# The recurrence of a hybrid layer stack: state sums by accumulating transposes, additions by identity products in PSUM, one drive moved from GpSimd to VectorE

## The chip, the cores and the metric

The kernel runs on one NeuronCore of a Trainium2 chip. The metric is the device time in microseconds of one execution; three executions of the kernel before gave 1309.19, 1311.18 and 1311.8 us, a median of 1311.18. All data are fp32. Engines are named as the profile names them: PE (TensorE), DVE (VectorE), ACT (ScalarE), POOL (GpSimd), SP (the queue that issues DMAs).

## What is computed

The input is 32 sequences of 256 tokens with 128 features. Four layers follow, each added to the residual x after a layer norm: linear attention, a feed-forward layer, the recurrence (a selective state space layer), and the feed-forward layer again. Only the recurrence is touched. Cut to what matters:

```python
xc, z = split(xz)                               # xz = layernorm(x) @ W_in, 256 channels each
xc = silu(causal_conv(xc, conv_w, 4 taps) + conv_b)
B_ssm = (xc @ W_xproj)[..., 16:]                # 16 states
delta = softplus(xc @ W_dt + b_dt)
dx = delta * xc
# for every token t, channel d, state n:
s = exp(delta * A) * s + dx * B_t
y = sum_n(s * B_t) + Dp * xc
x = x + (y * silu(z)) @ W_out
```

## The kernel before

**Units.** The work is cut into 16 units of two sequences, 512 tokens. The residual x lies in SBUF for the whole kernel, tokens on the partitions (`x_res`). The recurrence (`mamba_layer`) works with channels on the partitions, in two halves h of 128 channels, and with tokens in the free dimension.

**Steps.** A unit has 16 steps k: half h = k // 8, and two of the 16 states at a time (GS = 2). In one step

- ACT's `exps` computes the decays exp(delta * a) of two states into PSUM, two buffers deep (L1149);
- a *drive* computes dx * B into `states`, eight buffers deep. POOL does it for the k in POOL_DRIVES (L864), DVE for the others, from a copy of dx in PSUM (L913);
- DVE *scans*: s = decay * s + drive along the tokens (L923);
- POOL *reads out*: states * B, in place (L870);
- PE *reduces*: it adds the two products to the bank `ps_y` by products with the identity, 512 columns each (L1018, shown by the profile as L970). The first reduce of a half adds the skip term with `d_diag` (L1015).

After eight steps DVE takes the sum: `take_y` multiplies `ps_y` by silu(z) (L931). When both halves are taken, PE projects with `w_out` into `bank_b` and DVE adds the residual (`add_out`, L936).

**What feeds a unit.** During the steps of unit u the other inputs are made ready. For unit u + 2: the layer norm (DVE, POOL, ACT), its transposes, z and the convolution by four taps (PE, L970) with copies by ACT. For unit u + 1: `silu` on ACT (with two loads of function tables), B (`take_b`), and the softplus. The softplus of half h goes dt_matrix (PE into bank_b or bank_a), then on ACT Abs, Relu (in place in the bank), Exp, Ln(1 + .) into `dt_ln1p` (`softplus_dt`, L1130 to L1135), then DVE adds bank and `dt_ln1p` (`take_delta`, L905). POOL multiplies delta by xc (`take_dx`, L857), ACT copies one half of dx into PSUM (`copy_dx`, L1140).

**Order.** Each engine's order is written by hand in its `body(u, ph, first, last)`, as a list of "at step k do this". Semaphores alone tie the engines together, and each queue is strictly in order. Reduces trail the scans by two steps (LAG = 2). PE's banks `bank_a` and `bank_b` are shared in turn by the transposes, z, the convolution, B, the softplus products and the projection. SP saves B to DRAM and spreads it over the partitions.

## Time and profile before

| what | value |
|---|---|
| median of three executions | 1311.18 us |
| the profiled execution, its own time | 1311.65 us |
| its span | 1309.9 us |
| mean granted TensorE clock | 0.955 |
| busy: PE | 1121.7 us, 86% |
| busy: DVE | 1178.5 us, 90% |
| busy: POOL | 1151.3 us, 88% |
| busy: ACT | 772.7 us, 59% |
| first scan to end of last scan of the recurrence | 367.0 to 1230.2 us |

The span is what the profiler saw of the program; the time of the execution holds 1.7 us more around it. Busy time is the union of an engine's instructions. PE's is modelled from pipelined matmuls, so rows of start times say more than it does. An fp32 matmul leaves two records of MATMUL in the trace, an fp32 transpose one. The profile's granted clock is a share of full speed: 1.00 is 2.4 GHz, 0.50 is 1.2 GHz.

### The profile page before, as it was taken

How to read it: one execution, taken by the hardware profiler on the slowest of the kernel's cores; microseconds unless marked ns; L12 is line 12 of the kernel's file. 1: busy time of each engine (PE TensorE's matmuls, PEld its weight loads, DVE VectorE, ACT ScalarE, POOL GpSimd, SP SyncE). 2: the span in 40 equal slices, each digit the busy share in tenths (PEclk: the TensorE clock that was granted, in tenths of full speed). 3: DMA queues.
4: the chain of work that ended last, by engine and by line, in shares of the span. 5: the costliest groups of instructions: out<-in, count | busy, mean ns of one | idle time of the engine just before them, and what ended most of it. 6: DMA issues, size and time to landing. Idle time of an engine off the chain costs nothing. (4 is left out here: it accounts for less than half of the span.)

```text
span 1309.9 us, 14848 instructions
## 1 busy us (share of the span) xinstructions
PE 1121.7 (86%) x3680; PEld 592.4 (45%) x3680; DVE 1178.5 (90%) x1467; ACT 772.7 (59%) x1365; POOL 1151.3 (88%) x819
## 2 busy tenths in 40 slices
PE   5899999779688898988889889888888988987688
PEld 3676666657233343343333334334333333432366
DVE  4999999879289999999999999999999999899788
ACT  3544444377575756757566575765756657554295
POOL 5888878688189999999999999999999999999796
PEclk9999999979889998989989999998998999989989
DMA  5000000000040303113031130311303113030002
GB/s 179 1 1 0 0 0 0 1 1 2 33 188 39 129 0 130 77 54 130 1 129 77 54 129 0 129 69 62 130 0 129 74 56 129 1 129 0 1 33 97
DMA packets 14816, 78.37 MB, mean 60 GB/s; under 512 B 2848, under 2 KB 3616, under 8 KB 6432
## 3 DMA queue, kind: packets, MB, share of 16 engines
q1 hardware_dynamic: 14752, 77.70, 14.9%
q14 instruction: 47, 0.39, 0.1%
q8 instruction: 17, 0.28, 0.1%
HBM read 72.98 MB, written 4.72 MB: 59 GB/s over the span
## 5 line engine op out<-in xcount | busy, mean ns | idle before, releaser
L870 POOL TENSOR_TENSOR mamba_states<-mamba_states,mamba_b_all 128x1024 f32<-128x1024 f32 x256 | 597.9, 2362 | 31.8 <-DVE mamba_states L923 31.8
L923 DVE TENSOR_TENSOR_SCAN mamba_states<-mamba_decay,mamba_states 128x1024 f32<-128x1024 f32 x256 | 577.2, 2275 | 17.9 <-ACT mamba_decay L1149 17.9
L970 PE MATMUL mamba_ps_y<-mamba_states,ident 128*128 128x512 f32 x1024 | 498.6, 617 | 40.4 <-POOL mamba_states L870 40.3
L1149 ACT ACTIVATE mamba_decay<-mamba_delta,mamba_a_neg 128x510 f32<-128x510 f32 x512 | 331.1, 680 | 201.8 <-DVE mamba_states L923 199.4
L970 PEld LDWEIGHTS mamba_ps_y<-mamba_states,ident 128*128 128x128 f32 x1024 | 193.4, 196 | 304.9 <-issue 213.5
L913 DVE TENSOR_TENSOR mamba_states<-mamba_ps_dx,mamba_b_all 128x1024 f32<-128x1024 f32 x176 | 211.8, 1204 | 11.3 <-ACT mamba_ps_dx L1140 10.9
L864 POOL TENSOR_TENSOR mamba_states<-mamba_dx,mamba_b_all 128x1024 f32<-128x1024 f32 x80 | 188.9, 2361 | 0.2
L625 PE MATMUL att_ps_sum<-att_kv,att_triangle 128*128 128x288 f32 x512 | 142.5, 411 | 18.1 <-POOL att_kv L495 17.3
L495 POOL TENSOR_TENSOR att_kv<-att_qk,att_v_one 128x1152 f32<-128x1152 f32 x64 | 137.8, 2174 | 8.9 <-DVE att_qk L538 7.6
L625 PEld LDWEIGHTS att_ps_sum<-att_kv,att_triangle 128*128 128x128 f32 x512 | 91.6, 191 | 49.7 <-POOL att_kv L495 21.7
L970 PE MATMUL mamba_ps_y<-mamba_xc,mamba_d_diag 128*128 128x512 f32 x64 | 45.4, 798 | 70.4 <-DVE mamba_y_gated L931 70.4
L556 DVE TENSOR_REDUCE att_num_den<-att_prod 128x144 f32<-128x1152 f32 x64 | 91.0, 1422 | 12.4 <-ACT att_prod L719 11.2
L547 DVE TENSOR_TENSOR att_prod<-att_ps_sum,att_qk 128x576 f32<-128x576 f32 x128 | 94.3, 737 | 5.7 <-PE att_ps_sum L625 5.6
L377 ACT ACTIVATE ffn_xn<-x_res,ffn_shift,ffn_rstd 128x128 f32<-128x128 f32 x128 | 52.7, 483 | 29.9 <-POOL ffn_shift L247 29.9
L970 PE MATMUL mamba_bank_b<-mamba_xt,mamba_w_tap 128*128 128x512 f32 x128 | 59.8, 591 | 0.0
L970 PE MATMUL mamba_ps_t<-mamba_xt,mamba_w_tap 128*128 128x512 f32 x128 | 57.9, 594 | 0.0
L857 POOL TENSOR_TENSOR mamba_dx<-mamba_delta,mamba_xc 128x1024 f32<-128x1024 f32 x16 | 37.6, 2348 | 21.9 <-DVE mamba_delta L905 21.9
L158 ACT ACTIVATE att_xn<-x_res,att_shift,att_rstd 128x128 f32 (+1 forms) x64 | 26.3, 482 | 49.7 <-POOL att_shift L149 49.7
L510 POOL TENSOR_TENSOR att_att<-att_num_den,att_inv_den 128x256 f32<-128x256 f32 x32 | 20.2, 632 | 40.0 <-DVE att_inv_den L562 40.0
L970 PEld LDWEIGHTS mamba_ps_y<-mamba_xc,mamba_d_diag 128*128 128x128 f32 x64 | 11.6, 226 | 96.6 <-DVE mamba_y_gated L931 96.1
L613 PE MATMUL att_ps_qkv<-w_qkv,att_xt 128*128 128x384 f32 x128 | 49.4, 511 | 3.1 <-DVE att_qk L538 2.4
L1096 ACT COPY mamba_xt<-mamba_ps_t 128x512 f32<-128x512 f32 x16 | 9.4, 587 | 69.5 <-PE mamba_ps_t L167 69.5
(125 smaller groups left out, 1536.3 us busy)
## 6 DMA issues: line engine op xcount, KB each, us to landing
mamba_b_all<-b_rows SPq DMA_DIRECT2D x64, 1024.0 KB, 7.6
out_x<-x_res SPq DMA_DIRECT2D x16, 256.0 KB, 2.0
x_res<-in_x SPq DMA_DIRECT2D x1, 3584.0 KB, 13.2
x_res<-in_x SPq DMA_DIRECT2D x1, 512.0 KB, 3.6
conv_w<-in_conv_w SPq DMA_DIRECT2D x1, 512.0 KB, 4.7
b_rows<-mamba_b_t SPq DMA_DIRECT2D x16, 32.0 KB, 1.6
w_in<-in_W_in SPq DMA_DIRECT2D x1, 256.0 KB, 10.3
w_dt<-in_W_dt SPq DMA_DIRECT2D x1, 256.0 KB, 10.1
```

Source lines behind the costliest of these rows:

```text
L377: op = nc.scalar.activation(xn[:, u % 2, j * P:(j + 1) * P], unit(u, j * P, (j + 1) * P), ACT.Identity, bias=shift[:, u % NR, j:j + 1], sc ...
L495: nc.gpsimd.tensor_tensor(kv[:, s, t], k.broadcast_to([P, H, HE, HD]), v.broadcast_to([P, H, HE, HD]), ALU.mult).then_inc(kv_ready, 1)
L547: nc.vector.tensor_tensor(out, sums, q.unsqueeze(3).broadcast_to([P, NBK, HB, HE, HD]), ALU.mult).then_inc(prod_ready, 1)
L556: nc.vector.tensor_reduce(num_den[:, t], prod[:, t, :, :, 0:HD + t], AX_X, ALU.add).then_inc(reduced, 1)
L613: op = nc.tensor.matmul(ps_qkv[:, t, 0:3 * D], xt[:, par, j * P:(j + 1) * P], w_qkv[:], start=True, stop=True)
L625: op = nc.tensor.matmul(ps_sum[:, n % 2, b, 0:BC], triangle[:], kv[:, s, t, h:h + HB].rearrange("p h e d -> p (h e d)"), start=True, stop= ...
L864: nc.gpsimd.tensor_tensor(states[:, k % NSC], dx[:, ph % 2, h, :].unsqueeze(1).broadcast_to([P, GS, UC]), b_all[:, ph % 2, GS * j:GS * (j ...
L870: nc.gpsimd.tensor_tensor(states[:, k % NSC], states[:, k % NSC], b_all[:, ph % 2, GS * j:GS * (j + 1), :], ALU.mult).then_inc(read_out, 1)
L913: nc.vector.tensor_tensor(states[:, k % NSC], ps_dx[:].unsqueeze(1).broadcast_to([P, GS, UC]), b_all[:, ph % 2, GS * j:GS * (j + 1), :], A ...
L923: nc.vector.tensor_tensor_scan(flat, decay[:, k % ND].rearrange("p n s t -> p (n s t)"), flat, 0.0, ALU.mult, ALU.add).then_inc(scanned, 1)
L970: return nc.tensor.matmul(out, lhsT, rhs, start=start, stop=stop)
L1149: op = nc.scalar.activation(decay[:, k % ND, g, :, 1:SEQ], seqs(delta[:, ph % 2, h, :])[:, :, 1:SEQ], ACT.Exp, scale=a_neg[:, h, n:n + 1])
```

## The change

It changes the recurrence in six places.

1. POOL_DRIVES loses k = 4; DVE does that drive.
2. The sum over the states is formed token-major. Each `reduce` issues for each of its two states four PE transposes of 128 x 128 that accumulate in `ps_y`, in place of one identity product of 512 columns. The skip term, z (`z_matrix`) and so silu(z) and `y_gated` are token-major too, each in four products of 128 columns.
3. For the projection y has to be channel-major: `turn_y` transposes `y_gated` on PE into bank_b or bank_a, and ACT copies it into `y_t` (`copy_y`).
4. The softplus sum: PE adds `dt_ln1p` to the bank by an identity product (`sum_delta`), ACT copies the bank into `delta` (`copy_delta`). DVE's `take_delta` is gone.
5. The residual: `project_out` first puts `x_res` into bank_b by an identity product, the projection accumulates on it, and ACT writes the bank to `x_res` (`copy_out`). DVE's `add_out` is gone.
6. `y_gated` has one buffer in place of two.

```diff
-    POOL_DRIVES = (0, 4, 7, 8, 15)
+    POOL_DRIVES = (0, 7, 8, 15)
...
-            def take_delta(u, ph, h):
-                bank = (bank_b, bank_a)[h]
-                dve.wait_ge(dt_ln, DI * u + h + 1)
-                nc.vector.tensor_tensor(delta[:, ph % 2, h, :], bank[:], dt_ln1p[:, h, :],
-                                        ALU.add).then_inc(delta_ready, 1)
...
-                after(dve, out_ready, u - 1)
-                nc.vector.tensor_tensor(y_gated[:, ph % 2, h, :], ps_y[:], z_gate[:, ph, h, :],
+                after(dve, y_turned, DI * (u - 1) + h + 1)
+                nc.vector.tensor_tensor(y_gated[:, h, :], ps_y[:], z_gate[:, ph, h, :],
...
-            def add_out(u):
-                dve.wait_ge(out_ready, u + 1)
-                nc.vector.tensor_tensor(unit_cols(x_res, u), bank_b[:], unit_cols(x_res, u),
-                                        ALU.add).then_inc(x_ready, 1)
...
-                mm(seqs(bank[:]), w_in[:, (DI + h) * P:(DI + h + 1) * P], xt[:, :, TAPS - 1:TAPS - 1 + SEQ],
-                   True, True).then_inc(sem, 1)
+                for j in range(TU):
+                    t0 = TAPS - 1 + j * P % SEQ
+                    op = mm(bank[:, j * P:(j + 1) * P], xt[:, j * P // SEQ, t0:t0 + P],
+                            w_in[:, (DI + h) * P:(DI + h + 1) * P], True, True)
+                op.then_inc(sem, 1)
...
+            def sum_delta(u, h):
+
+                bank = (bank_b, bank_a)[h]
+                pe.wait_ge(dt_ln, DI * u + h + 1)
+                nc.tensor.matmul(bank[:], consts["ident"][:], dt_ln1p[:, h, :], start=False, stop=True,
+                                 skip_group_check=True).then_inc(delta_summed, 1)
...
-                    mm(ps_y[:], d_diag[:, h, :], xc[:, ph % 2, h, :], True, False)
+                    for t in range(TU):
+                        nc.tensor.matmul(ps_y[:, t * P:(t + 1) * P], xc[:, ph % 2, h, t * P:(t + 1) * P],
+                                         d_diag[:, h, :], start=t == 0, stop=False, skip_group_check=True)
                 pe.wait_ge(read_out, u * NI + k + 1)
                 for g in range(GS):
-                    op = mm(ps_y[:], consts["ident"][:], states[:, k % NSC, g, :], False, j == NJ - 1 and g == GS - 1)
+                    for t in range(TU):
+                        op = nc.tensor.matmul(ps_y[:, t * P:(t + 1) * P], states[:, k % NSC, g, t * P:(t + 1) * P],
+                                              consts["ident"][:], start=False, stop=j == NJ - 1 and g == GS - 1,
+                                              is_transpose=True, skip_group_check=True)
                 op.then_inc(reduced, 1)
...
+            def turn_y(u, h, last=False):
+
+                bank = (bank_b, bank_a)[h]
+                pe.wait_ge(y_taken, DI * u + h + 1)
+                if h == 0:
+                    after(pe, x_ready, u)
+                elif not last:
+                    pe.wait_ge(b_t_ready, u + 3)
+                for t in range(TU):
+                    op = nc.tensor.transpose(bank[:, t * P:(t + 1) * P], y_gated[:, h, t * P:(t + 1) * P],
+                                             consts["ident"][:])
+                op.then_inc(y_turned, 1)
...
+                pe.wait_ge(y_copied, DI * (u + 1))
                 pe.wait_ge(delta_ready, DI * NU if last else DI * (u + 2) + 1)
+                nc.tensor.matmul(bank_b[:], consts["ident"][:], unit_cols(x_res, u), start=True, stop=False,
+                                 skip_group_check=True)
...
+            def copy_delta(u, ph, h):
+
+                bank = (bank_b, bank_a)[h]
+                act.wait_ge(delta_summed, DI * u + h + 1)
+                nc.scalar.copy(delta[:, ph % 2, h, :], bank[:]).then_inc(delta_ready, 1)
+
+            def copy_out(u):
+                nc.scalar.activation(unit_cols(x_res, u), bank_b[:], ACT.Identity).then_inc(x_ready, 1)
...
+            def copy_y(u, h):
+                bank = (bank_b, bank_a)[h]
+                act.wait_ge(y_turned, DI * u + h + 1)
+                after(act, out_ready, u)
+                nc.scalar.copy(y_t[:, h, :], bank[:]).then_inc(y_copied, 1)
```

The orders by step, which the rows below show at work: `sum_delta(u + 1, h)` stands on PE at the head of steps 7 and 9, ahead of their reduce; `turn_y(u - 1, 1)` on PE and `copy_y(u - 1, 1)` on ACT in step 5, ahead of `copy_dx`; `turn_y(u, 0)` and `copy_y(u, 0)` in step 12; `copy_delta` on ACT in steps 7 and 9; `copy_out(u - 1)` in step 11, whose wait for the projection stands ahead of that step's decays; the second z copy moves from step 13 to 14, the second z product from 12 to 13.

**PE, a middle unit, from the reduce of k = 0 to that of k = 6.** `mamba_ps_t` is bank_a; a row of x2 with `mamba_states` is one reduce. Before:

```order
L970 MATMUL mamba_ps_y<-mamba_xc,mamba_d_diag 128x512
L970 MATMUL mamba_ps_y<-mamba_states,ident 128x512 x4
L970 MATMUL mamba_ps_t<-mamba_xc,w_b 16x512 x2
L970 MATMUL mamba_ps_y<-mamba_states,ident 128x512 x2
L970 MATMUL mamba_bank_b<-mamba_xc,w_dt 128x512 x2
L970 MATMUL mamba_ps_y<-mamba_states,ident 128x512 x4
L970 MATMUL mamba_ps_t<-mamba_xc,w_dt 128x512 x2
L970 MATMUL mamba_ps_y<-mamba_states,ident 128x512 x4
L970 MATMUL mamba_bank_b<-w_out,mamba_y_gated 128x128 x8
```

Now, where x8 with `mamba_states` is one reduce:

```order
L1009 MATMUL mamba_ps_y<-mamba_d_diag,mamba_xc 128x128 x4
L1014 MATMUL mamba_ps_y<-ident,mamba_states 128x128 x16
L952 MATMUL mamba_ps_t<-mamba_xc,w_b 16x512 x2
L1014 MATMUL mamba_ps_y<-ident,mamba_states 128x128 x8
L952 MATMUL mamba_bank_b<-mamba_xc,w_dt 128x512 x2
L1014 MATMUL mamba_ps_y<-ident,mamba_states 128x128 x8
L1028 MATMUL mamba_ps_t<-ident,mamba_y_gated 128x128 x4
L1014 MATMUL mamba_ps_y<-ident,mamba_states 128x128 x8
L952 MATMUL mamba_ps_t<-mamba_xc,w_dt 128x512 x2
L1001 MATMUL mamba_bank_b<-mamba_dt_ln1p,ident 128x512
L1014 MATMUL mamba_ps_y<-ident,mamba_states 128x128 x16
L1035 MATMUL mamba_bank_b<-x_res,ident 128x512
```

The transposes of y have come between the reduces of k = 3 and k = 4, the first delta sum ahead of the reduce of k = 5, and the residual product ahead of the projection.

**ACT, the same unit, steps 4 to 7.** `mamba_decay` rows are `exps`, two instructions a step. Before:

```order
L1123 COPY mamba_b_t<-mamba_ps_t 16x512
L1149 ACTIVATE mamba_decay<-mamba_delta,mamba_a_neg 128x2x255 x2
L1140 COPY mamba_ps_dx<-mamba_dx 128x512
L1149 ACTIVATE mamba_decay<-mamba_delta,mamba_a_neg 128x2x255 x2
L1130 ACTIVATE mamba_dt_ln1p<-mamba_bank_b,b_dt 128x512
L1132 ACTIVATE mamba_bank_b<-mamba_bank_b,b_dt 128x512
L1133 ACTIVATE mamba_dt_ln1p<-mamba_dt_ln1p 128x512
L1135 ACTIVATE mamba_dt_ln1p<-mamba_dt_ln1p 128x512
L1149 ACTIVATE mamba_decay<-mamba_delta,mamba_a_neg 128x2x255 x4
```

Now:

```order
L1146 COPY mamba_b_t<-mamba_ps_t 16x512
L1187 ACTIVATE mamba_decay<-mamba_delta,mamba_a_neg 128x2x255 x2
L1178 COPY mamba_y_t<-mamba_ps_t 128x512
L1172 COPY mamba_ps_dx<-mamba_dx 128x512
L1187 ACTIVATE mamba_decay<-mamba_delta,mamba_a_neg 128x2x255 x2
L1153 ACTIVATE mamba_dt_ln1p<-mamba_bank_b,b_dt 128x512
L1155 ACTIVATE mamba_bank_b<-mamba_bank_b,b_dt 128x512
L1156 ACTIVATE mamba_dt_ln1p<-mamba_dt_ln1p 128x512
L1158 ACTIVATE mamba_dt_ln1p<-mamba_dt_ln1p 128x512
L1187 ACTIVATE mamba_decay<-mamba_delta,mamba_a_neg 128x2x255 x2
L1164 COPY mamba_delta<-mamba_bank_b 128x512
L1187 ACTIVATE mamba_decay<-mamba_delta,mamba_a_neg 128x2x255 x2
```

The copy of y stands ahead of the copy of dx and of the decays of k = 7, and the copy of delta between the decays of k = 8 and those of k = 9.

## Rows read from the trace of the kernel before

**Rows 1.** Windows of the layer: its first 15 units; one unit; the next unit. Columns in the first line.

```profile
core 0: us, PE busy (x) PEld busy (x) DVE busy (x) ACT busy (x) POOL busy (x), PEclk, DMA share, GB/s
367.00:1183.20 816.20, 716.16 (x1768) 309.45 (x1767) 774.69 (x605) 520.64 (x822) 781.30 (x385) 0.96 0.20 79
638.10:695.20 57.10, 52.05 (x128) 22.59 (x127) 52.01 (x42) 34.89 (x56) 55.34 (x28) 0.94 0.19 75
695.20:747.40 52.20, 43.73 (x114) 18.87 (x113) 51.69 (x42) 34.78 (x56) 49.71 (x26) 1.00 0.20 81
```

**Rows 2.** Who waited for whom, first 15 units: total us, times, longest.

```profile
POOL mamba_states L870 <- DVE mamba_states L923: 31.8, 26, 2.1
DVE mamba_states L923 <- ACT mamba_decay L1149: 17.9, 25, 1.6
DVE mamba_y_gated L931 <- PE mamba_ps_y L970: 14.8, 7, 2.4
DVE mamba_states L913 <- ACT mamba_ps_dx L1140: 7.8, 9, 0.9
PE mamba_ps_y L970 <- DVE mamba_y_gated L931: 67.7, 29, 4.5
```

**Rows 3.** Timeline of DVE, one unit: start, busy, line, operation.

```profile
709.59 6.65 DVE L923 TENSOR_TENSOR_SCAN mamba_states<-mamba_decay,mamba_states 128x1024 f32<-128x1024 f32 x3 [0.38 <-ACT mamba_decay L1149]
...
719.47 0.66 DVE L905 TENSOR_TENSOR mamba_delta<-mamba_bank_b,mamba_dt_ln1p 128x512 f32<-128x512 f32 x1
720.05 1.21 DVE L913 TENSOR_TENSOR mamba_states<-mamba_ps_dx,mamba_b_all 128x1024 f32<-128x1024 f32 x1
721.18 2.28 DVE L923 TENSOR_TENSOR_SCAN mamba_states<-mamba_decay,mamba_states 128x1024 f32<-128x1024 f32 x1
```

**Rows 4.** Timeline of POOL, same unit, steps 2 to 9.

```profile
710.76 2.35 POOL L870 TENSOR_TENSOR mamba_states<-mamba_states,mamba_b_all 128x1024 f32<-128x1024 f32 x1
...
715.39 13.94 POOL L870 TENSOR_TENSOR mamba_states<-mamba_states,mamba_b_all 128x1024 f32<-128x1024 f32 x6
```

**Rows 5.** Timeline of PE, same unit, steps 8 to 11.

```profile
724.77 1.95 PE L970 MATMUL mamba_bank_b<-w_out,mamba_y_gated 128*128 128x128 f32 x16
726.55 1.88 PE L970 MATMUL mamba_ps_y<-mamba_states,ident 128*128 128x512 f32 x4
731.91 1.13 PE L970 MATMUL mamba_ps_y<-mamba_xc,mamba_d_diag 128*128 128x512 f32 x2 [3.48 <-DVE mamba_y_gated L931]
732.88 1.88 PE L970 MATMUL mamba_ps_y<-mamba_states,ident 128*128 128x512 f32 x4
734.59 0.60 PE L167 MATMUL mamba_ps_t<-ident,mamba_xn 128*128 128x128 f32 x4
735.03 1.88 PE L970 MATMUL mamba_ps_y<-mamba_states,ident 128*128 128x512 f32 x4
```

**Rows 6.** Windows around one stretch at the lower granted clock.

```profile
457.20:464.00 6.80, 6.18 (x11) 2.97 (x12) 6.80 (x5) 0.72 (x2) 6.80 (x4) 0.50 0.00 0
464.00:467.40 3.40, 3.40 (x9) 1.50 (x9) 1.81 (x2) 2.43 (x5) 3.40 (x2) 1.00 0.00 0
```

**Rows 7.** Timeline of PE in that stretch.

```profile
459.69 3.62 PE L970 MATMUL mamba_ps_y<-mamba_states,ident 128*128 128x512 f32 x4
463.10 1.04 PE L167 MATMUL mamba_ps_t<-ident,mamba_xn 128*128 128x128 f32 x4
463.96 1.91 PE L970 MATMUL mamba_ps_y<-mamba_states,ident 128*128 128x512 f32 x4
```

**Rows 8.** Timelines of ACT and DVE behind another such stretch.

```profile
682.95 0.59 ACT L1096 COPY mamba_xt<-mamba_ps_t 128x512 f32<-128x512 f32 x1 [5.96 <-PE mamba_ps_t L167]
...
684.86 2.29 DVE L923 TENSOR_TENSOR_SCAN mamba_states<-mamba_decay,mamba_states 128x1024 f32<-128x1024 f32 x1 [1.38 <-ACT mamba_decay L1149]
```

**Rows 9.** Timeline of DVE at the layer's end.

```profile
1235.86 0.69 DVE L931 TENSOR_TENSOR mamba_y_gated<-mamba_ps_y,mamba_z_gate 128x512 f32<-128x512 f32 x1 [5.68 <-PE mamba_ps_y L970]
...
1238.71 0.69 DVE L936 TENSOR_TENSOR x_res<-mamba_bank_b,x_res 128x512 f32<-128x512 f32 x1 [2.16 <-PE mamba_bank_b L970]
```

More of the change, by code:

```diff
@@ L955, in body @@
                         front.vector_stats(dve, u + 2)
-                    if k == 7 and not last:
-                        take_delta(u + 1, (ph + 1) % 4, 0)
-                    if k == 9 and not last:
-                        take_delta(u + 1, (ph + 1) % 4, 1)
-                    if k == 10 and not first:
-                        add_out(u - 1)
             over_units(dve, body, 4)
             take_y(NU - 1, (NU - 1) % 4, 1)
-            add_out(NU - 1)
         @block.tensor
@@ L1006, in dt_matrix @@
                     pe.wait_ge(b_t_ready, u + 1)
+                    after(pe, y_copied, DI * (u - 1))
                 for i in range(DI):
@@ L1039, in _ @@
             dt_matrix(0, 0, 1)
+            sum_delta(0, 0)
+            sum_delta(0, 1)
             transpose(1)
@@ L1048, in body @@
                 for k in range(NI):
+                    if k == 7 and not last:
+                        sum_delta(u + 1, 0)
+                    if k == 9 and not last:
+                        sum_delta(u + 1, 1)
                     if k >= LAG:
@@ L1058, in body @@
                         dt_matrix(u + 1, (ph + 1) % 4, 0)
+                    if k == 5 and not first:
+                        turn_y(u - 1, 1, last)
                     if k == 6 and not last:
@@ L1061, in body @@
                     if k == 8 and not first:
-                        project_out(u - 1, (ph + 3) % 4, last)
+                        project_out(u - 1, last)
                     if k == 10 and is_unit(u + 2):
@@ L1066, in body @@
                         z_matrix(u + 2, 0)
-                    if k == 12 and is_unit(u + 2):
+                    if k == 12:
+                        turn_y(u, 0)
+                    if k == 13 and is_unit(u + 2):
                         z_matrix(u + 2, 1)
@@ L1076, in _ @@
                 reduce(NU - 1, (NU - 1) % 4, k)
-            pe.wait_ge(x_ready, NU - 1)
-            project_out(NU - 1, (NU - 1) % 4, True)
+            turn_y(NU - 1, 1, True)
+            project_out(NU - 1, True)
         @block.scalar
@@ L1128, in softplus_dt @@
                 act.wait_ge(ready, u + 1)
-                after(act, delta_ready, DI * (u - 1) + h + 1)
+                after(act, delta_summed, DI * (u - 1) + h + 1)
                 nc.scalar.activation(dt_ln1p[:, h, :], bank[:], ACT.Abs, bias=b_dt[:, h:h + 1]).then_inc(dt_abs, 1)
@@ L1169, in body @@
                 for k in range(NI):
+                    if k == 11 and not first:
+                        act.wait_ge(out_ready, u)
                     if k + 1 < NI:
@@ L1175, in body @@
                         silu(u + 1, (ph + 1) % 4)
+                    if k == 5 and not first:
+                        copy_y(u - 1, 1)
+                    if k == 12:
+                        copy_y(u, 0)
                     if k == 5:
                         copy_dx(u, ph, 1)
+                    if k == 7 and not last:
+                        copy_delta(u + 1, (ph + 1) % 4, 0)
+                    if k == 9 and not last:
+                        copy_delta(u + 1, (ph + 1) % 4, 1)
+                    if k == 11 and not first:
+                        copy_out(u - 1)
                     if k == 9 and is_unit(u + 2):
@@ L1183, in body @@
                         copy_z(u + 2, (ph + 2) % 4, 0)
-                    if k == 13 and is_unit(u + 2):
+                    if k == 14 and is_unit(u + 2):
                         copy_z(u + 2, (ph + 2) % 4, 1)
@@ L1197, in _ @@
             over_units(act, body, 4)
+            copy_y(NU - 1, 1)
+            act.wait_ge(out_ready, NU)
+            copy_out(NU - 1)
 def load_later_weights(sp, ffn_w, mamba_w, d):
```

23 lines of the change are left out of this document (12 added, 11 removed).

## The prediction

> **What bounds the kernel now.** I read first the windows of the recurrence: 15 units from the first scan of the layer to the first scan of the last unit take 816.2 us, 54.41 us each [rows 1]. Over them DVE is busy 774.69 us, 51.65 us a unit, and POOL 781.30 us, 52.09 us a unit [rows 1]. Two engines are almost full, and each lacks 2 to 3 us a unit. PE shows 716.16 us, 47.7 us a unit, ACT 34.7.
>
> Second, the waits. DVE's three add up: 17.9 for a decay from ACT, 14.8 for PE's sum at the gate product, 7.8 for dx in PSUM, 40.5 us in all, 2.7 us a unit [rows 2]. 51.65 + 2.7 gives the 54.4. POOL waits 31.8 us for scans, 2.1 a unit, so 52.09 + 2.1 gives nearly the same [rows 2]. DVE's chain of scans sets the pace, POOL follows with no room.
>
> Third, where DVE's waits come from. Units are not alike: one takes 57.1 us at a mean clock of 0.94, the next 52.2 at 1.00 [rows 1]. The long one holds about 6.8 us at the lower granted clock, as another pocket of the layer shows it at 0.50, which is 1.2 of 2.4 GHz [rows 6]. Such a pocket follows PE's idle time ahead of the skip term, 3.48 us for the gate product in one unit [rows 5], 67.7 us in 29 waits in all [rows 2]. At 0.50 four matmul records start 3.41 us apart instead of 1.71, and four transposes take 0.86 instead of 0.44 [rows 5, 7]. ACT then waits 5.96 us for PE's transposes, the decays behind that copy in its queue come late, and DVE stands 1.38 us [rows 8].
>
> **The change, part by part.** I call what DVE does for one k a step; starts of successive rows, or a row of several divided by their number, give what an instruction costs its queue.
>
> DVE. A delta addition costs 720.05 - 719.47 = 0.58 us, a drive 1.13, a scan 6.65/3 = 2.20 with its small overlap [rows 3]. Two delta additions and one residual addition of the same shape go: -1.74. The drive k = 4 comes from POOL: +1.13. DVE's work becomes 51.65 - 0.61 = 51.04 us.
>
> POOL. A read costs 13.9/6 = 2.32 us, and a read and a drive together 715.39 - 710.76 = 4.63, so a drive as much [rows 4]. POOL's work becomes 52.09 - 2.32 = 49.8 us. It loses its place beside DVE.
>
> PE. An fp32 matmul of 512 columns leaves two records of 0.43 us, 0.86 us together; four transposes of 128 columns leave four records of 0.11, 0.44 us together; eight 128-column matmuls (sixteen records) take 1.78 us [rows 5]. Each of 32 states a unit goes from one matmul to four transposes: 32 x (0.86 - 0.44) = -13.4 us. The skip term and z, each twice a unit, now go in four pieces at 8 x 0.111 = 0.89 for 0.86: +0.1 in all. New are the two delta sums (2 x 0.86), the residual by identity (0.86) and eight transposes of y (0.88): +3.5. Counted from the records, PE now has 100 of 0.428 us, four transposes and the projection, 45.0 us a unit; it goes to 35.2. Those 9.9 us buy nothing by themselves; they take the backlog away that turned a pocket of low clock into waits.
>
> ACT. Five copies of 512 columns out of PSUM at 0.59 [rows 8]: +2.9 us, to 37.6 of some 52. That has room as a sum. As an order it is the weak point: `copy_y(u-1, 1)` now stands in step 5 ahead of `copy_dx` and of the exponentials for k = 7. It waits for PE's `turn_y`, which stands behind `reduce(u, 3)`, which waits for POOL's read of k = 3. That read ends at 710.76 + 2.35 = 713.1 [rows 4], while the scan of k = 5 starts at 709.59 + 2.20 = 711.8 [rows 3]. With POOL a drive lighter I put its end about 1 us into step 5, the turned y at 2.6, the two copies done at 3.8, the exponentials at 5.1. DVE wants them after two scans and a drive, 2 x 2.20 + 1.13 = 5.5. It fits by 0.4 us at the full clock and misses by 1 to 2.5 us at the lower one. `copy_y(u, 0)` in step 12 stands in the same way ahead of the decays for k = 14. `sum_delta` puts a wait for ACT's logarithm at the head of PE's queue, with a reduce behind it; that reduce waits for POOL's read anyway, which I cost at nothing while POOL's lag covers it, else 0.9.
> What gets easier: step 2 had no DVE drive beside ACT's silu and two table loads; it has one now, 1.13 us more cover. And each k is reduced in 0.88 us instead of 1.71, so PE's sums reach the gate products sooner.
>
> How much of DVE's 2.7 us of waits is left? Below by nothing: 0.2. Above by what they are now, 2.7, or by one long unit's excess in every unit, 57.1 - 52.2 = 4.9. PE now stands idle more, before both gate products, so I expect a pocket in nearly every unit instead of every second one, but each costs less, since PE has 16 us a unit to catch up in. I take 1.6, nearer the middle because the two effects pull against each other. Unit: 51.04 + 1.6 = 52.6 us, 1.8 less than 54.41; 15 units: -27.
>
> Ends. At the start the two deltas go DVE 0.66 to PE 0.86 plus copy 0.59: +0.8. At the end from the last gate product to the residual there were 2.85 us [rows 9]; there are now transposes 0.44, a copy 0.59, the residual and projection 2.64, a copy 0.59, with three handoffs of about 0.2: near 5.0, less 0.8 for the last reduce: +1.3. The last unit loses one POOL drive and gains one on DVE: -0.5. Sum: -27 + 0.8 + 1.3 - 0.5 = -25.4. The profiled execution took 1311.65 us (span 1309.9), 0.5 above the median 1311.18. That gives **1286 us**.
>
> **A rule against it.** In the stretch at 0.50, four transposes stood among the last work before the clock came back to 1.00 [rows 6, 7]. So transposes did not keep it down there, with matmuls around them; a stretch of hardly anything but transposes is not in the rows.
> The Trainium skill (TensorE: Matmul & The Clock Gate, Part 4: PE-mode transpose) says that the full clock does not engage for transpose mode, since it does not count as busy in the same way. By that rule most of PE's work here would run at the lower clock and the time would be that of the second rival; the stretch above speaks mildly against it.
>
> **Rivals.** (1) *The waits go altogether.* PE is never late, DVE waits 0.2: unit 51.2, 15 x -3.2 + 2 = 1266 us. For it: 10 us of PE work gone. Against: the 0.4 us margin at step 5.
> (2) *PE's clock stays low where it transposes, and PE becomes the bound.* Transposes are 128 x 0.11 + 0.88 + 0.44 = 15.4 us of PE's 35.2; at twice that the work is 50.6 us, and the waits at the gate products, 67.7/15 = 4.5 us a unit [rows 2], cannot be filled: 55.1 us, 0.7 over 54.41, so 1311.65 + 10 + 2 = 1324 us. It decides for slower once more than 54.4 - 4.5 - 35.2 = 14.7 us of PE's work a unit are doubled.
> (3) *The handoffs ACT to PE to ACT eat it.* Every unit loses 1 to 2.5 us at step 5 and as much at step 12: waits 2.7 to 3.5, unit 53.7 to 54.5, near 1306 us, at worst no change.
> (4) *The transposing sum is not cheaper*, since it accumulates. Then PE stays at 48.6 us and waits remain as now or grow: 51.04 + 3.0, about 1308. The transposes in the rows do not accumulate; nothing else differs.
>
> **How the numbers follow.** Forecast 0.50 (1275 to 1297); (1) 0.18; (3) 0.16; (2) 0.12; (4) 0.04. Faster by over 0.2% (2.6 us, about what a measurement can tell here): 0.50 + 0.18, 0.11 of (3), 0.02 of (4) = 0.81. Within: 0.04 of (3), 0.01 of (4) = 0.05. Slower: (2) and the rest, 0.14. The range leaves out (2) and the tails of (1) and (3): 1262 to 1308. SP's queue and its DMAs are as before, and nothing on them is moved.
>
> **What would show it.** Scans of successive units 52 to 53 us apart; DVE busy near 51 us a unit, POOL near 49.8; DVE's waits for PE's sum gone, those for decays 1 to 2 us a unit, in steps 6 to 8 and 14; PE near 35 us a unit where the clock is full; four transposes of states 0.44 us apart. It is wrong if units stay above 54, if PE's records run at twice their time for most of a unit, or if POOL rather than DVE is without idle time.

## The result and the profile after

The changed kernel takes 1304.47 us (median of 6, 1302.36 to 1305.37), the kernel before in the same comparison 1310.57 us: a ratio of 0.9949, 95% interval 0.9937 to 0.9962. It is faster by 6 us, where 25 were forecast. The time lies in the range, but 18 us above the point, and the gain is a quarter of the forecast one.

The windows of the recurrence, as in [rows 1]: first the 15 units from the first scan of the layer to the first scan of the last unit, then two single units.

```profile
core 0: us, PE busy (x) PEld busy (x) DVE busy (x) ACT busy (x) POOL busy (x), PEclk, DMA share, GB/s
369.50:1172.30 802.80, 610.65 (x3274) 438.36 (x3273) 766.21 (x577) 554.99 (x895) 747.99 (x369) 0.91 0.20 80
688.80:741.90 53.10, 40.82 (x221) 29.70 (x220) 51.16 (x40) 36.97 (x61) 49.27 (x26) 0.91 0.20 81
741.90:795.50 53.60, 41.43 (x231) 28.96 (x230) 50.97 (x41) 37.29 (x61) 51.66 (x27) 0.96 0.20 80
```

A unit takes 802.8/15 = 53.52 us instead of 54.41. DVE is busy 51.08 us of it, POOL 49.87, ACT 37.0; the forecast had 51.04, 49.8 and 37.6. PE is busy 40.7 us, and the mean granted clock fell from 0.96 to 0.91. DVE's idle time is 53.52 - 51.08 = 2.4 us a unit, against 2.7 before [rows 2] and 1.6 in the forecast. The waits over the same window, total us, times, longest:

```profile
PE mamba_ps_y L1014 <- POOL mamba_states L872: 101.6, 46, 4.6
...
PE mamba_ps_y L1009 <- DVE mamba_y_gated L927: 82.4, 29, 4.9
POOL mamba_states L872 <- DVE mamba_states L919: 51.9, 50, 2.9
...
DVE mamba_states L909 <- ACT mamba_ps_dx L1172: 18.1, 17, 2.8
DVE mamba_states L919 <- ACT mamba_decay L1187: 17.0, 26, 2.0
```

DVE's wait for PE's sum is gone (it was 14.8 us). Its wait for dx in PSUM (L909, now the drive) has grown from 7.8 to 18.1 us; the wait for decays (L919, now the scan) stands at 17.0 against 17.9. By step, DVE's 35.9 us of gaps lie: 13.7 at step 15 (dx), 9.9 at step 14 (decays), 5.0 at step 7, 7.1 at steps 8 to 10.

How a unit comes to the wait at step 14, on ACT, steps 12 to 14 (start, busy, line, operation, idle before it and what ended it):

```profile
732.57 0.58 ACT L1178 COPY mamba_y_t<-mamba_bank_b 128x512 f32<-128x512 f32 x1 [1.36 <-PE mamba_bank_b L1028]
733.05 0.59 ACT L1125 COPY mamba_z_gate<-mamba_ps_t 128x512 f32<-128x512 f32 x1
733.53 2.53 ACT L1187 ACTIVATE mamba_decay<-mamba_delta,mamba_a_neg 128x510 f32<-128x510 f32 x4
736.20 0.58 ACT L1125 COPY mamba_z_gate<-mamba_bank_b 128x512 f32<-128x512 f32 x1
736.68 0.60 ACT L1172 COPY mamba_ps_dx<-mamba_dx 128x512 f32<-128x512 f32 x1
```

on DVE, steps 14 and 15,

```profile
734.96 2.29 DVE L919 TENSOR_TENSOR_SCAN mamba_states<-mamba_decay,mamba_states 128x1024 f32<-128x1024 f32 x1 [0.90 <-ACT mamba_decay L1187]
737.49 1.23 DVE L909 TENSOR_TENSOR mamba_states<-mamba_ps_dx,mamba_b_all 128x1024 f32<-128x1024 f32 x1 [0.24 <-ACT mamba_ps_dx L1172]
```

and on PE, steps 12 to 14:

```profile
731.06 1.04 PE L1014 MATMUL mamba_ps_y<-ident,mamba_states 128*128 128x128 f32 x8
731.93 0.60 PE L1028 MATMUL mamba_bank_b<-ident,mamba_y_gated 128*128 128x128 f32 x4
734.12 1.09 PE L1014 MATMUL mamba_ps_y<-ident,mamba_states 128*128 128x128 f32 x8 [1.59 <-POOL mamba_states L872]
735.05 1.06 PE L952 MATMUL mamba_bank_b<-w_in,mamba_xt 128*128 128x128 f32 x8
738.74 1.83 PE L1014 MATMUL mamba_ps_y<-ident,mamba_states 128*128 128x128 f32 x8 [2.64 <-POOL mamba_states L872]
```

Read from the end. DVE's drive at 737.49 waits for `copy_dx` (ACT 736.68), here only 0.24 us. That copy is the last of a row of things on ACT: the second z copy at 736.20, two steps' decays at 733.53, the first z copy at 733.05 and the copy of y at 732.57, which had waited 1.36 us for PE's transposes of y (731.93). The decays behind that copy are what the scan at 734.96 waited 0.90 us for. Seven of the 15 units have such a wait of 0.7 to 0.9 us at step 14, two have one of 1.9 and 2.0.

The 13.7 us at step 15 lie elsewhere: five units, with waits of 1.75 to 2.84 us, make 12.0 of them. One of the five, rows of POOL, PE, ACT and DVE:

```profile
834.56 2.37 POOL L859 TENSOR_TENSOR mamba_dx<-mamba_delta,mamba_xc 128x1024 f32<-128x1024 f32 x1
...
839.20 2.35 POOL L872 TENSOR_TENSOR mamba_states<-mamba_states,mamba_b_all 128x1024 f32<-128x1024 f32 x1
...
841.61 1.97 PE L1014 MATMUL mamba_ps_y<-ident,mamba_states 128*128 128x128 f32 x8 [3.19 <-POOL mamba_states L872]
843.37 1.71 PE L952 MATMUL mamba_bank_b<-w_in,mamba_xt 128*128 128x128 f32 x8
...
845.17 0.58 ACT L1125 COPY mamba_z_gate<-mamba_bank_b 128x512 f32<-128x512 f32 x1 [2.28 <-PE mamba_bank_b L952]
845.66 0.60 ACT L1172 COPY mamba_ps_dx<-mamba_dx 128x512 f32<-128x512 f32 x1
...
846.47 1.22 DVE L909 TENSOR_TENSOR mamba_states<-mamba_ps_dx,mamba_b_all 128x1024 f32<-128x1024 f32 x1 [2.72 <-ACT mamba_ps_dx L1172]
```

POOL's read ends at 841.55; PE, which had waited 3.19 us for it, starts the reduce, and behind that the second z product. ACT waits 2.28 us for the product with the second z copy, and the copy of dx stands behind it. dx itself had been ready since 836.9, where POOL's product of delta and xc ended. So the input was there, and the copy waited for its place in the queue. The lower clock has a part in it: in all five units it begins within 1.2 us of the start of step 14's scan (here PE's eight records at 841.61 and at 843.37 take 1.97 and 1.71 us for 1.04 and 1.06), which is some 1.5 us of the 2.72, an estimate from these rows.

The first unit's PE rows show the pace too: at 738.74 eight transposes take 1.83 us where those of 731.06 take 1.04. That is the lower clock, 0.50. At the layer's end it stands again, and the granted clock is 0.50 from 1227.20 to 1230.40:

```profile
1224.66 0.69 DVE L927 TENSOR_TENSOR mamba_y_gated<-mamba_ps_y,mamba_z_gate 128x512 f32<-128x512 f32 x1 [4.87 <-PE mamba_ps_y L1014]
...
1227.20 2.08 PE L1035 MATMUL mamba_bank_b<-x_res,ident 128*128 128x512 f32 x2 [0.68 <-ACT mamba_y_t L1178]
...
1229.07 2.61 PE L1039 MATMUL mamba_bank_b<-w_out,mamba_y_t 128*128 128x128 f32 x16
...
1231.71 0.60 ACT L1167 ACTIVATE x_res<-mamba_bank_b 128x512 f32<-128x512 f32 x1 [4.57 <-PE mamba_bank_b L1039]
```

The residual and the projection take 1229.07 - 1227.20 = 1.87 us and 2.6 us, for 0.86 and 1.78 in the forecast. From the start of the gate product to the start of `copy_out` it is 7.05 us, where there were 2.85 and the forecast had near 5.0. In e3_early_dx, one of the kernels below, the end is the same work and the clock was 1.00 there:

```profile
1212.65 0.69 DVE L927 TENSOR_TENSOR mamba_y_gated<-mamba_ps_y,mamba_z_gate 128x512 f32<-128x512 f32 x1 [4.00 <-PE mamba_ps_y L1014]
...
1217.67 0.60 ACT L1167 ACTIVATE x_res<-mamba_bank_b 128x512 f32<-128x512 f32 x1 [3.00 <-PE mamba_bank_b L1039]
```

That is 5.02 us.

The ends cost more than the +1.6 us of the forecast: the first scan starts at 369.5 instead of 367.0 us (+2.5), the last unit takes 47.5 us instead of 47.0 (+0.5), and from the end of the last scan to the end of the program it is 83.0 us instead of 79.7 (+3.3). So 15 x -0.89 + 6.3 = -7.1 us, the difference of the spans, 1302.8 to 1309.9. Of the +2.5 at the start, 1.1 us come between ACT's last logarithm and POOL's product dx (1.87 us for 0.80), which is the way of the delta sum; 0.9 us are there already at the first copy of a transposed x, and 0.5 us are the tap products (4.39 us for 3.91). The kernels of the experiments start their first scan between 365.5 and 369.8 us.

### The profile page after: what moved, and what is told of

It is laid out like the page before. It is cut to its first block and busy times, and to the rows that moved or that the text cites. A ratio compares the mean times of both kernels' runs of the same rounds, so it can differ in the third digit from the quotient of the medians.

```text
span 1302.8 us, 18272 instructions
## 1 busy us (share of the span) xinstructions
PE 1015.8 (78%) x5312; PEld 741.4 (57%) x5312; DVE 1168.6 (90%) x1435; ACT 810.7 (62%) x1445; POOL 1115.6 (86%) x803
## 5 line engine op out<-in xcount | busy, mean ns | idle before, releaser
L919 DVE TENSOR_TENSOR_SCAN mamba_states<-mamba_decay,mamba_states 128x1024 f32<-128x1024 f32 x256 | 578.7, 2277 | 17.8 <-ACT mamba_decay L1187 17.0
L1014 PE MATMUL mamba_ps_y<-ident,mamba_states 128*128 128x128 f32 x2048 | 303.2, 301 | 113.3 <-POOL mamba_states L872 113.0
L1014 PEld LDWEIGHTS mamba_ps_y<-ident,mamba_states 128*128 128x128 f32 x2048 | 264.6, 156 | 188.3 <-POOL mamba_states L872 136.0
L909 DVE TENSOR_TENSOR mamba_states<-mamba_ps_dx,mamba_b_all 128x1024 f32<-128x1024 f32 x192 | 230.9, 1203 | 46.2 <-ACT mamba_ps_dx L1172 46.1
L866 POOL TENSOR_TENSOR mamba_states<-mamba_dx,mamba_b_all 128x1024 f32<-128x1024 f32 x64 | 151.1, 2361 | 0.1
L1009 PE MATMUL mamba_ps_y<-mamba_d_diag,mamba_xc 128*128 128x128 f32 x256 | 45.6, 332 | 88.1 <-DVE mamba_y_gated L927 88.1
L1009 PEld LDWEIGHTS mamba_ps_y<-mamba_d_diag,mamba_xc 128*128 128x128 f32 x256 | 38.4, 229 | 96.1 <-DVE mamba_y_gated L927 95.6
L952 PE MATMUL mamba_ps_t<-mamba_xt,mamba_w_tap 128*128 128x512 f32 x128 | 68.2, 682 | 0.0
L158 ACT ACTIVATE att_xn<-x_res,att_shift,att_rstd 128x128 f32 (+1 forms) x64 | 26.4, 482 | 49.9 <-POOL att_shift L149 49.9
L348 PEld LDWEIGHTS ffn_ps_r<-wr,ffn_xr 128*128 128x128 f32 x256 | 33.1, 196 | 22.2 <-issue 12.0
```

The costliest lines, as they stand in the source:

```text
L866: nc.gpsimd.tensor_tensor(states[:, k % NSC], dx[:, ph % 2, h, :].unsqueeze(1).broadcast_to([P, GS, UC]), b_all[:, ph % 2, GS * j:GS * (j ...
L909: nc.vector.tensor_tensor(states[:, k % NSC], ps_dx[:].unsqueeze(1).broadcast_to([P, GS, UC]), b_all[:, ph % 2, GS * j:GS * (j + 1), :], A ...
L919: nc.vector.tensor_tensor_scan(flat, decay[:, k % ND].rearrange("p n s t -> p (n s t)"), flat, 0.0, ALU.mult, ALU.add).then_inc(scanned, 1)
L952: return nc.tensor.matmul(out, lhsT, rhs, start=start, stop=stop)
L1009: nc.tensor.matmul(ps_y[:, t * P:(t + 1) * P], xc[:, ph % 2, h, t * P:(t + 1) * P], d_diag[:, h, :], start=t == 0, stop=False, skip_group_ ...
L1014: op = nc.tensor.matmul(ps_y[:, t * P:(t + 1) * P], states[:, k % NSC, g, t * P:(t + 1) * P], consts["ident"][:], start=False, stop=j == N ...
```

## The experiments

**Theory A, the order:** DVE's work fell as forecast, but two of ACT's instructions stand in its queue where they hold back decays and dx; the time is in their places. **Theory B, POOL:** it was what bound the kernel before, and the moved drive alone explains the gain. **Theory C, the clock:** PE at 1.2 GHz is late whatever the order is.

Each run was compared with the kernel before on the same chip. The groups e1 to e4, e5 to e8 and e9 to e12 ran on three chips, where its medians were 1309.8, 1309.8 and 1310.8 us (12, 10 and 24 executions), so differences of microseconds across groups are good to about 1 us.

| kernel | us | ratio to before, 95% interval | us a unit | DVE busy | POOL busy | DVE waits, 15 units |
|---|---|---|---|---|---|---|
| before | 1310.6 | 1 | 54.41 | 51.65 | 52.09 | 40.9 |
| changed | 1304.5 | 0.9949 (0.9937 to 0.9962) | 53.52 | 51.08 | 49.87 | 35.9 |
| e1_pool4 | 1314.7 | 1.0037 (1.0024 to 1.0049) | 54.08 | 50.30 | 52.06 | 56.0 |
| e2_dve4 | 1319.4 | 1.0074 (1.0055 to 1.0093) | 54.76 | 52.78 | 49.88 | 29.1 |
| e3_early_dx | 1287.8 | 0.9803 (0.9760 to 0.9846) | 52.76 | 50.95 | 49.86 | 26.4 |
| e4_sum_only | 1320.9 | 1.0073 (1.0052 to 1.0094) | 54.47 | 52.81 | 49.92 | 24.0 |
| e5_late_y | 1306.6 | 0.9963 (0.9938 to 0.9987) | 53.55 | 51.09 | 49.89 | 36.1 |
| e6_both | 1276.6 | 0.9735 (0.9719 to 0.9752) | 51.84 | 50.90 | 49.84 | 13.3 |
| e7_fill_mm | 1274.7 | 0.9717 (0.9699 to 0.9736) | 51.82 | 50.88 | 49.84 | 13.3 |
| e8_fill_tr | 1273.0 | 0.9714 (0.9690 to 0.9738) | 51.77 | 50.88 | 49.82 | 12.7 |
| e9_before_dx | 1307.6 | 0.9974 (0.9964 to 0.9984) | 54.12 | 51.61 | 52.07 | 36.9 |
| e10_no_turn | 1313.6 | 1.0022 (1.0013 to 1.0032) | 54.37 | 50.89 | 49.95 | 51.5 |
| e11_pool4_both | 1315.4 | 1.0024 (1.0011 to 1.0038) | 54.26 | 50.10 | 52.06 | 61.8 |
| e12_adds_both | 1287.9 | 0.9821 (0.9803 to 0.9840) | 52.76 | 52.54 | 49.89 | 2.6 |

The last four columns are of each kernel's profiled execution, over its own first 15 units; the waits are the gaps between DVE's instructions there. The profiled executions lie within 2.8 us of the medians, but for e4_sum_only, where it is 1315.7 us for a median of 1320.9.

### One part undone or alone: the drive

e1_pool4 gives the drive k = 4 back to POOL in the changed kernel; e2_dve4 moves it to DVE in the kernel before.

```diff
-    POOL_DRIVES = (0, 7, 8, 15)
+    POOL_DRIVES = (0, 4, 7, 8, 15)
```

> The changed kernel with one part undone: the drive k = 4 back on POOL. Its units take 53.5 us now, DVE working 51.1 of them. Theory A (order: ACT's copies behind PE's transposes make the waits, the drive is nearly free): DVE's work falls to 50.0 us a unit, the waits stay near 2.4, POOL's work rises to 52.1; DVE and POOL together give 53 to 53.5 us a unit, within 0.3% of 1304.5 us. Theory B (POOL was the bound, and the moved drive is what made the kernel faster): POOL at 52.1 plus its waits of 2.1 gives 54.4 us a unit again, 1317 us.

> The kernel before with one part of the change alone: the drive k = 4 on DVE. DVE's work rises from 51.65 to 52.8 us a unit. Theory A: the drive alone gives nothing or costs, since DVE's work and ACT's and PE's waits make the unit: 52.8 + 2 to 2.7 = 54.8 to 55.5 us, 1316 to 1327 us. Theory B: POOL was the bound and the unit gets shorter, down to 53.5 us, 1297 us.

Undoing it costs 10 us (1314.7 for 1304.5; the two intervals against the kernel before lie apart). DVE's work falls to 50.3 us, and its waits rise from 35.9 to 56.0, where theory A had them stay. Theory B's 1317 is nearer than theory A's 1304. But the drive alone makes the kernel before slower by 9.6 us: there DVE's 52.8 us of work is then the bound, with 1.9 us of waits, a little less than A said. That is far from theory B's 1297. So neither engine alone was the bound. POOL and DVE were both nearly full, and taking 2.3 us from the one is worth something only if the other has been relieved too.

### The order on ACT: dx, then y

e3_early_dx moves one copy ahead by one step:

```diff
-                    if k == 14:
+                    if k == 13:
                         copy_dx(u + 1, (ph + 1) % 4, 0)
```

> The changed kernel with ACT's copy of the next unit's dx in step 13 in place of step 14, so ahead of the second z copy and of the decays for k = 15. DVE now waits 13.7 us in all at step 15 for that copy. Theory A (order): most of the 13.7 us go, 1292 to 1297 us. Theory C (clock: PE at 1.2 GHz is late whatever the order, so the wait moves to the next decay): less than 3 us of it, 1301 to 1305 us.

1287.8 us, 17 less than the changed kernel, which is more than the 8 to 12 of theory A, and far outside C. PE even spent more time at 1.2 GHz over the 15 units, 160 us for 144 in the changed kernel. The wait at step 15 is gone; in the profiled execution (1290.51 us) the 15 units are 15 x (53.52 - 52.76) = 11.4 us shorter, 9.5 of it DVE's waits, and the part behind the last scan, 80.1 us for 83.0, gives 3 more, most of it the clock at the layer's end shown above and not the order. The four executions lie between 1277.94 and 1290.51, so one of them ran clearly better than the profiled one; which waits that one lacked was not profiled.

e5_late_y moves the copy of y of half 0 behind the decays for k = 14:

```diff
-                    if k == 12:
+                    if k == 13:
                         copy_y(u, 0)
```

> The changed kernel with ACT's copy of y of half 0 in step 13 in place of step 12, so behind the decays for k = 14. DVE waits 9.9 us in all at step 14 for those decays, and 13.7 us at step 15 for dx. Theory A (order): the 9.9 us go, but PE's second z product waits for that copy and is 3 us later, so step 15 gets worse: 1298 to 1306 us. If step 15 does not move: 1294 us. Theory C (clock alone): within 0.2% of the changed kernel.

1306.6 us: nothing gained. By its time alone the run does not tell the theories apart: it lies 0.6 us above A's 1298 to 1306 and within C's 0.2% of the changed kernel. The waits of DVE on ACT do, total us, times, longest:

```profile
DVE mamba_states L909 <- ACT mamba_ps_dx L1172: 25.9, 21, 2.7
DVE mamba_states L919 <- ACT mamba_decay L1187: 9.3, 22, 2.0
```

The decays' wait fell from 17.0 to 9.3 us and the one for dx rose from 18.1 to 25.9; by step, 9.9 us at step 14 became 0.5 and 13.7 at step 15 became 20.1. The wait moved one step on, as theory A expected, since the second z product waits for the copy of y. e6_both makes both moves.

> The changed kernel with both orders: the copy of dx in step 13, and the copy of y of half 0 in step 13. Theory A: the waits of steps 14 and 15 are both gone, DVE's waits are 0.8 us a unit, 1277 to 1283 us. Theory C: no better than with the early copy of dx alone, 1287.8 us, or worse.

1276.6 us, 28 less than the changed kernel and just below theory A's 1277 to 1283; theory C had no better than 1287.8. Its window and its waits:

```profile
368.60:1146.20 777.60, 606.12 (x3274) 434.28 (x3273) 763.55 (x577) 556.13 (x895) 747.66 (x369) 0.91 0.21 83
```

```profile
DVE mamba_states L919 <- ACT mamba_decay L1187: 6.2, 14, 1.9
DVE mamba_y_gated L927 <- PE mamba_ps_y L1014: 5.7, 10, 1.3
...
DVE mamba_states L909 <- ACT mamba_ps_dx L1172: 1.2, 2, 0.6
```

DVE is busy 50.90 us of 51.84. Steps 14 and 15 hold 0.5 us of waits for 23.6. Since e5 alone is worth nothing and e3 alone 17 us, the two moves are not a sum: the second is worth 11 us once the first is there (less against e3's best execution, which is at 1277.94). PE is at 1.2 GHz for 136 us of the 15 units, hardly less than the changed kernel's 144, and 28 us are gone: theory C is out as the main cause.

### The clock: extra work on PE where it waits

In e7_fill_mm and e8_fill_tr the kernel e6_both has extra work at the head of step 10, written into bank_a just before the transposes of the layer norm overwrite it. Here as in [rows 5] PE waits there for the gate product.

```diff
+                    if k == 10 and is_unit(u + 2):
+                        after(pe, delta_ready, DI * (u + 2))
+                        for r in range(2):
+                            mm(bank_a[:], consts["ident"][:], w_in[:, 0:UC], True, True)
                     if k >= LAG:
                         reduce(u, ph, k - LAG)
```

> The kernel with both orders, and two extra fp32 matmuls of 512 columns on PE (1.72 us, into a bank that is overwritten next, so no result depends on them) at the head of step 10, where PE waits for the gate product of half 0. Theory C: the stretches at 1.2 GHz behind that gate product go, DVE's waits in steps 11 to 15 fall further; time 3 to 8 us below the kernel with both orders. If the extra work only costs: 0 to 10 us above it. In either case the low-clock time in the layer, 144 us in the changed kernel, should fall by a third or more if idle time there is what brings it.

e8_fill_tr has in place of the two products

```diff
+                        for r in range(16):
+                            nc.tensor.transpose(bank_a[:, r % TU * P:(r % TU + 1) * P],
+                                                w_in[:, r % TU * P:(r % TU + 1) * P],
+                                                consts["ident"][:])
```

> As the kernel with two extra matmuls, but the extra work is sixteen 128x128 transposes (1.76 us) in the same place. If transposes hold the granted clock as matmuls do, its low-clock time and its time are those of the kernel with extra matmuls, within 2 us. If they do not, its low-clock time is that of the kernel with both orders, and it is slower than the one with extra matmuls.

The windows of the 15 units, with extra matmuls and with extra transposes:

```profile
368.50:1145.80 777.30, 621.22 (x3330) 433.02 (x3329) 763.31 (x576) 556.78 (x895) 747.53 (x369) 0.92 0.21 83
```

```profile
367.80:1144.30 776.50, 620.23 (x3498) 448.59 (x3497) 763.15 (x576) 556.56 (x895) 747.16 (x369) 0.92 0.21 83
```

The mean granted clock is 0.92 in both, 0.91 without. Over the whole span it is 0.926 and 0.925 for 0.917. In microseconds at 1.2 GHz, summed from the trace's record of the clock over the 15 units, that is 118 and 118 for 136 in e6_both (144 in the changed kernel, 66 before). The low-clock time did not fall by a third, only by an eighth: one kind left and another grew. Stretches that began during step 10 sum to 37.5 us in e6_both, 6.8 with extra matmuls and 3.4 with extra transposes; those that began during step 14 to 34.1, 64.9 and 64.9 us (steps counted by DVE's scans). PE in the kernel with extra transposes, its steps 13 and 14:

```profile
722.05 1.53 PE L1014 MATMUL mamba_ps_y<-ident,mamba_states 128*128 128x128 f32 x8 [3.20 <-POOL mamba_states L872]
723.38 1.91 PE L952 MATMUL mamba_bank_b<-w_in,mamba_xt 128*128 128x128 f32 x8
726.68 1.10 PE L1014 MATMUL mamba_ps_y<-ident,mamba_states 128*128 128x128 f32 x8 [1.39 <-POOL mamba_states L872]
```

PE stands 3.20 us for POOL's read, as it does in e6_both (3.21 us), and the records behind it take 1.53 and 1.91 us where 1.04 and 1.13 are usual. The waits of DVE did not change (13.3, 13.3, 12.7 us), and the times, 1274.7 and 1273.0 for 1276.6, cannot be told from it: the intervals overlap. So with a good order 18 us less of low clock buys nothing that can be measured, and what was forecast of theory C for e7, a gain of 3 to 8 us, is not shown. In the order of the changed kernel the low clock does cost something: the five long waits at step 15 all stand in units where it begins close to the start of step 14, the other ten units have at most 0.4 us there. How much it costs in time is open, as no run took it away in that order. e3 and e6 have 51 and 34 us of it beginning at step 14 and no wait at step 15: with the copy of dx ahead of the z copy, it no longer reaches DVE there.

The two fillers agree within the noise, which answers the prediction's rule against it: sixteen transposes held the granted clock as two matmuls of the same length did. All four executions of each show it, at mean clocks of 0.922 to 0.926 where e6_both has 0.913 to 0.917. The Trainium skill (TensorE: Matmul & The Clock Gate, Part 4: PE-mode transpose) says that the full clock does not engage for transposes. By that, e8 would have had the low-clock time of e6_both, 136 us; its trace has 118.

### Without and with the other parts

e9_before_dx is the kernel before with the early copy of dx alone, by the same two lines as e3.

> The kernel before, with the copy of dx in step 13 in place of 14 and nothing else. DVE waits 8.2 us in all at step 15 there. If the better order is worth as much without the change as with it: 1310 - 8 = 1302 us, down to 1294. If the kernel before cannot use it, since POOL with 52.1 us of work a unit follows at once: 1306 to 1311 us.

1307.6 us, 3 less than before (0.9974, 0.9964 to 0.9984), where the changed kernel gains 17. That is within the 1306 to 1311 of a kernel that cannot use the better order. The wait at step 15 goes, and reappears as a wait for PE's sum at step 3, 20.7 us for 14.8. So the 34 us between before and e6_both are not the order's alone.

e10_no_turn has every part but the transposing sum: on the kernel before, POOL_DRIVES without 4, `sum_delta`, `copy_delta`, the residual product and `copy_out` as in the diff of the change, and the early copy of dx; `reduce`, z and `y_gated` stay as before.

> The kernel before with every part of the change but the transposing sum: the DVE drive k = 4, the delta sum and the residual by identity products in PSUM with their copies by ACT, and the copy of dx in step 13. No y has to be turned. DVE's work is 51.0 us a unit as in the changed kernel, PE's 45.0 + 2.6 = 47.6 us of records. If the transposing sum is what makes room on PE: PE is late at the gate products, waits of 2.5 us or more, unit over 53.5 us, 1298 to 1312 us. If PE's load does not matter as long as DVE's work is 51.0: unit 52 to 52.5, 1278 to 1286 us.

1313.6 us, slower than before by 0.2%, and 1.6 us above what was expected if PE's room matters. Window, and DVE's wait for the sums:

```profile
368.20:1183.80 815.60, 749.32 (x1854) 324.87 (x1853) 763.46 (x577) 544.04 (x866) 749.30 (x370) 0.97 0.20 78
```

```profile
DVE mamba_y_gated L925 <- PE mamba_ps_y L950: 51.1, 28, 4.2
```

DVE's work is 50.9 us as in e6_both; PE's records fill 749.3 of 815.6 us, 50.0 a unit, and DVE stands 51.1 us for its sums, most of it at step 3. The forecast said that the 9.9 us of PE "buy nothing by themselves"; without them the other parts are worth nothing. Between e10 and e6 lie 37 us. The transposing sum by itself on the kernel before was not run, so what it is worth without the other parts stays open.

e11_pool4_both and e12_adds_both undo one part each in e6_both: the drive back to POOL, or the delta and residual sums back on DVE (with the `take_delta` and `add_out` of the kernel before).

> The kernel with both orders (1276.6 us, 51.84 us a unit), the drive k = 4 back on POOL. POOL's work is 52.1 us a unit, DVE's 49.8. POOL is then the bound: unit 52.6 to 53.5 us, 1288 to 1302 us. If POOL did not bind, DVE's 49.8 plus 0.9 of waits: 50.7, 1260 us.

> The kernel with both orders, the delta sum and the residual sum back on DVE. DVE's work rises by 1.74 to 52.7 us a unit. If the moved additions are worth their whole time on DVE: unit 53.5 us, 1276.6 + 26 = 1302 us. If ACT's copies give part of it back in the changed kernel: 1290 to 1298 us.

e11 is a miss: 1315.4 us, 39 above e6_both, for a drive of 2.3 us a unit. Window and waits:

```profile
369.70:1183.60 813.90, 625.99 (x3274) 440.57 (x3273) 751.51 (x562) 556.47 (x895) 780.95 (x384) 0.90 0.20 79
```

```profile
PE mamba_ps_y L1014 <- POOL mamba_states L872: 140.1, 65, 3.5
...
DVE mamba_states L919 <- ACT mamba_decay L1187: 22.5, 42, 2.1
DVE mamba_y_gated L927 <- PE mamba_ps_y L1014: 22.3, 14, 2.7
...
DVE mamba_states L909 <- ACT mamba_ps_dx L1172: 15.9, 13, 1.5
```

It is no better than e1_pool4, 1314.7 us, so with this drive on POOL the good order is worth nothing either. The drive stands on POOL in step 0, ahead of that step's read: the reads of k = 0 to 6 start on average 4.6 us behind the ends of their scans, for 2.1 in e6_both, and the reads of k = 11 to 14 4.2 us behind in both. So PE waits 140.1 us for reads, and DVE in turn 22.3 us for PE's sum (step 3) and 22.5 and 15.9 us for decays and dx (steps 7 to 10). I had put POOL's price by its work alone. The unit is 2.2 us longer than that work, and in this time POOL itself waits for scans (29.8 us in all), so no engine is busy all the time, and the engines wait for each other in a ring.

e12 is at 1287.9 us, 11 above e6_both and below both of its expectations. Its window:

```profile
367.40:1158.80 791.40, 572.09 (x3187) 425.81 (x3187) 788.23 (x621) 532.39 (x851) 748.43 (x370) 0.89 0.20 82
```

DVE is busy 52.54 of 52.76 us. The moved additions take 1.64 us a unit off DVE and give 0.7 back in waits, 0.92 net: 3.5 of those 10.7 us are at step 9, whose decays stand behind the copy of delta, and 5.4 are waits for PE's sum at step 3. The same undoing in the changed order (e4_sum_only) costs 16 us.

```diff
-            def copy_delta(u, ph, h):
...
+            def take_delta(u, ph, h):
+                bank = (bank_b, bank_a)[h]
+                dve.wait_ge(dt_ln, DI * u + h + 1)
+                nc.vector.tensor_tensor(delta[:, ph % 2, h, :], bank[:], dt_ln1p[:, h, :],
+                                        ALU.add).then_inc(delta_ready, 1)
```

> The changed kernel with the delta sum and the residual sum back on DVE (no identity products, no copies of them by ACT); the transposing sum and the DVE drive k = 4 stay. DVE's work is 51.1 + 1.74 = 52.8 us a unit. Theory A (the waits of steps 14 and 15 are from the transposes of y and the z products, not from the moved additions): waits stay near 2 us, unit 54.8 us, about 1322 us. If the moved additions made the waits: waits near 1, unit 53.8, about 1307 us.

It came out at 1320.9 us, where theory A put it (about 1322). In its profiled execution DVE's work is 52.8 us and its waits are 24.0, 16.3 of them at step 14, so those are not from the moved additions. At steps 9 and 10 it has none, where the changed kernel has 5.4 us: there the decays stand behind the copy of delta. (DVE also has its additions to do in these steps again, which no run separates.)

## Why the prediction was right and wrong

**Right.** DVE's work after the change: 51.04 said, 51.08 measured. POOL's: 49.8 and 49.87. ACT's: 37.6 and 37.0. The waits for decays, 1 to 2 us a unit said, are 17.0/15 = 1.1. The accumulating transposes were as cheap as said, so rival 4 is out. Eight transposes 0.88 us apart: 731.93 - 731.06 = 0.87. DVE's waits for PE's sum gone. More low clock: 33 stretches in the 15 units for 10, in nearly every unit instead of every second. The reason given for it had a poor example: the 3.48 us of PE's idle time in [rows 5] belong to a unit whose clock stayed at 1.00 [rows 1], while the stretch of [rows 6] does stand in such a place, with 3.60 us without work on PE ahead of 457.82. PE did not become the bound, so the second rival, with the rule beside it, did not happen; transposes are 15.4 us of PE's 35.2 in the forecast's own count, less than the "most" of that passage.

**The step that failed** is the term "I take 1.6" for DVE's waits; they measure 2.4. The forecast reached it between two ends without placing the waits, and it put the wait for dx in PSUM at nothing: that one alone is 18.1/15 = 1.2 us a unit.

- It named `copy_y(u-1, 1)` in step 5 as the weak point, worked out in detail; steps 6 and 7, where its lateness shows, hold 5.2 of 35.9 us.
- It named `copy_y(u, 0)` in step 12 in one sentence and in rival 3, without counting it in the sum: 9.9 us, at step 14.
- It did not count what stands behind `copy_delta`: steps 8 to 10 hold 7.1 us, and the two kernels without that copy have 0.9 and 0.1 there.
- It did not see `copy_dx` in step 14 at all: 13.7 us at step 15, the largest. That copy had been late before (8.2 of DVE's 40.9 us of gaps stood at step 15, and [rows 2] have its 7.8). The change moved the second z copy from step 13 to 14, directly ahead of it, and the second z product on PE from step 12 to 13, behind a reduce that waits for POOL's read, and it put the copy of y in the same queue.

0.8 us a unit are 12 us.

**The ends** are the second mis-sized term, +6.3 for +1.6, 4.7 us. At the end it took the price of PE's work at the full clock, but the residual and the projection ran at the lower one, 2.0 us more; at the full clock, in e3_early_dx, the forecast's 5.0 us are met. At the start the delta sum's way cost 1.1 us for 0.8, and 1.4 us more came ahead of it, in part again the clock (tap products 4.39 us for 3.91).

The units are 15 x (53.52 - 52.64) = 13.2 us above the forecast, 12 of them waits and the rest DVE's work and rounding; with the 4.7 of the ends that makes the 18 us. What happened is rival 3 (1306 us) in its mechanism and half in its place: handoffs from ACT through PE and back ate the gain, behind step 12 as it says, and hardly at step 5; the wait for dx it does not have. That the time lies in the stated range is no merit of the 1.6 us, as the range was drawn around the rivals too. e6_both shows what the engines' work allows once two copies stand elsewhere: 1276.6 us, between the point and rival 1.

**Open:** how much time the low clock costs in the changed kernel's own order, why e3_early_dx had one execution 9 to 13 us below its others (1277.94 us for 1286.5 to 1290.5), and what the transposing sum is worth alone.
